# A longer row for each token of the feed-forward middle: 76 words in place of 64

## The chip, the cores and the metric

The kernel runs on one core of one Trainium2 chip. The metric is the time of one execution on the device in microseconds (us). TensorE is written PE in the rows, its weight loads PEld, VectorE DVE, ScalarE ACT, and SyncE, which issues the DMAs, SP.

## The reference

The input is x, 8 batches of 1024 tokens with 128 numbers each, all float32. Two residual steps follow each other:

```
x = x + layernorm(attention(layernorm(x)))     # 2 heads of 64, softmax over 1024 keys
x = x + layernorm(ffn(layernorm(x)))

# ffn: the batch's 1024x128 numbers are read as 128 rows of 1024 (32x32)
h = kmoe(x, W_up, A_up, B_up)        # 32x32 -> 64x64 for each row
h = gelu(h)
y = kmoe(h, W_down, A_down, B_down)  # 64x64 -> 32x32

# kmoe: logits = x @ W_router.T (64 experts), the best two, softmax of the two
#       out = sum over the two of prob * A[expert] @ xs @ B[expert].T
```

A "token" of the feed-forward part is thus a row of 1024 numbers, 128 of them in a batch, and its middle h is a 64x64 matrix. The second router multiplies all 4096 numbers of that middle with W_down, which gives 64 logits for each token.

## The kernel before, in words

One list of steps, `PROGRAM`, sets the order of the work on every engine. It goes through the 8 batches in turns. In a turn the feed-forward part of one batch is interleaved with the attention of the next batches, step by step, as the word list at the head of the file has it. Each engine walks the same list and does its own part of each step, and semaphores tie the engines together. The weights lie in SBUF throughout.

The names that matter here:

- `tok` is the tile that holds the middle h, and `hid` is the same memory seen as [q, g, p]: 128 partitions, 64 groups g, and 64 words p in each group. Before, a group's 64 words follow the last group's without a gap, so a step of one in g is 64 words or 256 bytes.
- `stage2` (L730) makes h on TensorE; VectorE adds the bias and writes it to `hid` (L562); ScalarE applies gelu in place (L374), in four pieces of 1024 words.
- `dlogits` (L742) is the second router. For each of the 64 columns p, TensorE takes as weights `hid[64h:64h+64, :, p]`, which is 64 words that lie one group apart, and as the moving operand `wdn[..., p, :]`, 64 words in a row. Two products for each p, one for each half h of the partitions; the results of even and odd p go to different halves of the output partitions, in two banks. The step comes in eight parts of eight columns: parts 0 to 3, then the attention step `scores` 14, then parts 4 to 7, then `scores` 15.
- `top2` of the second router (L436 and on) waits for the last part of `dlogits`; the picking of experts, the gathers (L597) and the products `dstage1` (L756) and `dstage2` (L773) come after it.
- `dstage1` and `dstage2` take weights from `hid` as well, but along a group: 64 or 32 words in a row. VectorE writes the result of `dstage1` back to `hid` (L567).
- `stage1` (L716) takes its weights from another tile, `xq`, 32 words with a step of 32 words, which is 128 bytes.

A float32 product is two matmul instructions with a weight load each, so that the 1024 products of `dlogits` over all batches (64 columns, 2 halves, 8 batches) are 2048 in the trace.

Of the kernel before, what the change touches and what calls it, by code (L numbers as in the profile page):

```python
# [16 lines left out]
P = 128  # L17
# [5 lines left out]
D1, F1 = 32, 64  # L23
G = P // 2
# [3 lines left out]
UNITS = HEADS * QH  # L28
KEYS = UNITS * T
RING = 8  # L30
EPS = 1e-5
RMS_FLOOR = 1e-16
EXP_TOP = 80.0
# [113 lines left out]
def build_program(nc, x, w_qkv, w_o, bo, ln_affine, gammas, gamma_cols, tables, w_up, w_down, bias_up, bias_down, scales, shape_consts, out):  # L147
    with ExitStack() as ctx:
        def sb(name, shape, dt=F32):
            return ctx.enter_context(nc.sbuf_tensor(name, shape, dt))  # L150
# [31 lines left out]
        qT = sb("qT", [P, N])  # L182
        pT = sb("pT", [P, RING, BANK])
        y = sb("y", [P, T, C])
# [6 lines left out]
        xq = sb("xq", [P, D1, Q])  # L191
        gb = sb("gb", [P, G * F1])
        ga = sb("ga", [P, G * F1])
        tok = sb("tok", [P, G * F1])
        ydn = sb("ydn", [P, T, C])
        up_b, up_t = gb[:, :].rearrange("q (g k p) -> q g k p", g=Q, k=2), gb[:, :].rearrange("q (g s p) -> q g s p", g=Q, s=2)
        up_a = ga[:, :].rearrange("q (s g p) -> q s g p", s=2, g=Q)
        dn_a, dn_b, hid = [a[:, :].rearrange("q (g p) -> q g p", g=G) for a in (gb, ga, tok)]
        stage = [a[:, 2048 * i:2048 * i + 2048] for a in (gb, ga) for i in range(2)]
        gamma_rows = tok[:, 0:2 * C].rearrange("p (k c) -> p k c", k=2)  # L200
        lg = sb("lg", [P, E])
# [94 lines left out]
        def _(act):  # L296
# [6 lines left out]
            for step, b, i in PROGRAM:  # L303
# [18 lines left out]
                elif step == "scores":  # L322
                    for h in range(HEADS):
                        n = KEYS * b + 2 * i + h
                        if n >= RING:
                            act.wait_ge(S["pv_filled"], n + 1 - RING)
                        act.wait_ge(S["scores_filled"], n + 1)
                        A.activation(pT[:, n % RING, :], banks[h][:, :], ACT.Exp, bias=shift[:, 0:1],  # L328
                                     scale=k_scale[b % 2][:, i % T, h:h + 1]).then_inc(S["probs_ready"], 1)
# [47 lines left out]
        def _(dve):  # L377
# [48 lines left out]
            def factors(step):  # L426
                a, c = (1.0 + EPS, EPS * EPS) if step == "norm1" else (1.0, EPS)
                chain.then(V.tensor_scalar(rv[:, 0:T], mv[:, NORM_SLOT[step], :, 1], a, c, ALU.mult, ALU.add))
                slot = NORM_SLOT[step]
                rsqrt(T, factor[:, slot, 0, :])  # L430
                V.scalar_tensor_tensor(out=factor[:, slot, 1, :], in0=mv[:, slot, :, 0], scalar=-1.0, in1=factor[:, slot, 0, :],
                                       op0=ALU.mult, op1=ALU.mult).then_inc(S[step + "_ready"], 1)
# [140 lines left out]
        def _(pe):  # L573
# [30 lines left out]
            for step, b, i in PROGRAM:  # L604
# [32 lines left out]
                elif step == "values":  # L637
# [4 lines left out]
                    for q in range(4):  # L642
                        for j in range(2):
                            last = M(banks[2 + h][G * j:G * j + G, VW * q:VW * q + VW], pT[:, i % RING, P * q + G * j:P * q + G * j + G],  # L644
                                     vv[b % 2][:, kt, h, :], start=(kt == 0 and q == 0), stop=(kt == T - 1 and q == 3))
# [179 lines left out]
```

## Time and profile before

| What | Value |
|---|---|
| Time, median of 3 runs | 890.55 us (887.78 to 893.08) |
| The profiled execution | 890.63 us, span 888.9 us |
| Mean granted clock of TensorE | 0.948 |
| TensorE busy (matmul) | 763.1 us, 86% of the span |
| TensorE matmuls, each with a weight load | 20,896 |
| TensorE weight loads | 560.9 us, 63% |
| VectorE busy | 654.2 us, 74% |
| ScalarE busy | 461.7 us, 52% |

The span is the time from the first to the last instruction of the profiled execution; the 1.7 us beside it lie around it. A row of a group of instructions gives how many there were, the time for which at least one of them ran, the mean duration of one, and the idle time of the engine before them with what ended it. Since matmuls are pipelined, the mean duration of one is far longer than the distance from one to the next, and that distance is read from the length of an uninterrupted piece. "issue" as a releaser means that the engine waited for nothing that the profile shows.

### The profile page before, as it was taken

The page shows a single profiled execution, that of the slowest core. Times are in us where ns is not written, and L with a number is a line of the kernel's source. Part 1 is how long each engine was busy: PE and PEld are TensorE (multiplying, and loading weights), DVE is VectorE, ACT ScalarE, POOL GpSimd, SP SyncE. Part 2 cuts the span into 40 slices and gives each one's busy share as a digit, 9 for nine tenths or more (in the row PEclk, how much of TensorE's full clock was granted, in tenths as well). Part 3 has the DMA queues.
Part 4 walks back from the last instruction along what each step waited for, and adds up shares of the span by engine and source line. Part 5 has one row for each costly group of instructions (what it writes and reads, how often), then busy time and mean ns, then how long its engine had stood idle before and what let it go on. Part 6 is the DMA issues. An engine that isn't in the chain of part 4 may idle for free.

```text
span 888.9 us, 45434 instructions
## 1 busy us (share of the span) xinstructions
PE 763.1 (86%) x20896; PEld 560.9 (63%) x20896; DVE 654.2 (74%) x1889; ACT 461.7 (52%) x905; POOL 0.2 (0%) x4
## 2 busy tenths in 40 slices
PE   3799898989999999989999999999798998857661
PEld 1356465866688657856677657866486657744661
DVE  3877696579968888579858986889657793878453
ACT  4475755537564756457554747475554635340321
POOL 0000000000000000000000000000000000000000
PEclk9799999999999999999999999999999999957875
DMA  9500000000000100010000000010000000000000
GB/s 226 180 2 1 26 2 4 3 8 23 4 4 4 51 3 5 3 52 3 5 3 26 29 3 4 4 52 3 3 4 27 4 4 4 4 26 3 4 27 24
DMA packets 4862, 19.22 MB, mean 22 GB/s; under 512 B 1089, under 2 KB 1601, under 8 KB 4033
## 3 DMA queue, kind: packets, MB, share of 16 engines
q1 hardware_dynamic: 4672, 16.32, 5.9%
q8 instruction: 164, 2.69, 1.3%
q14 instruction: 26, 0.20, 0.1%
HBM read 12.13 MB, written 4.19 MB: 18 GB/s over the span
## 4 chain that ended last, share of the span: by engine, by line
PE 67%; DVE 19%; issue 7%; ACT 5%; DMA 0%; ACTq 0%; DVEq 0%
PE bank L635 13%; PE bank L644 12%; PE ring L742 9%; PE ring L716 6%; PE ring L615 5%; PE ring L756 3%; PE ring L730 3%; DVE bn L420 3%; PE ring L601 3%; PE ring L773 3%; PE ring L597 3%; PE ring L657 2%; ACT y L366 1%; DVE mv L423 1%; PE ring L624 1%
## 5 line engine op out<-in xcount | busy, mean ns | idle before, releaser
L328 ACT ACTIVATE pT<-bank,shift,k_scale 128x512 f32<-128x512 f32 x256 | 185.2, 774 | 144.0 <-PE bank L635 142.9
L635 PE MATMUL bank<-qT,kT 64*128 64x512 f32 x512 | 166.7, 656 | 9.9 <-ACT pT L328 8.9
L644 PEld LDWEIGHTS bank<-vv,pT 128*64 128x64 f32 x4096 | 132.0, 138 | 55.4 <-issue 53.2
L644 PE MATMUL bank<-vv,pT 128*64 128x65 f32 x4096 | 149.9, 225 | 2.1 <-issue 1.0
L742 PEld LDWEIGHTS ring<-wdn,tok 64*64 64x64 f32 x2048 | 76.1, 246 | 8.8 <-issue 5.3
L742 PE MATMUL ring<-wdn,tok 64*64 64x64 f32 x2048 | 78.1, 309 | 2.8 <-ACT tok L374 2.7
L773 PEld LDWEIGHTS ring<-ga,tok 64*32 64x32 f32 x4096 | 45.9, 115 | 52.7 <-issue 51.1
L635 PEld LDWEIGHTS bank<-qT,kT 64*128 64x128 f32 x512 | 49.1, 188 | 45.1 <-ACT pT L328 28.9
L773 PE MATMUL ring<-ga,tok 64*32 64x32 f32 x4096 | 54.2, 204 | 25.3 <-issue 23.9
L716 PE MATMUL ring<-gb,xq 32*32 32x64 f32 x4096 | 55.9, 239 | 14.0 <-issue 10.5
L716 PEld LDWEIGHTS ring<-gb,xq 32*32 32x32 f32 x4096 | 50.1, 143 | 27.0 <-issue 18.1
L555 DVE STREAM_TRANSPOSE ga<-ring 128x512 f32<-128x512 f32 x64 | 66.1, 1078 | 0.0
L555 DVE STREAM_TRANSPOSE gb<-ring 128x512 f32<-128x512 f32 x64 | 61.0, 1052 | 0.5
L313 ACT ACTIVATE sq<-ring 128x256 f32<-128x256 f32 x64 | 25.2, 394 | 64.7 <-PE ring L615 64.5
L562 DVE TENSOR_TENSOR tok<-ring,bup 128x512 f32<-128x512 f32 x64 | 40.4, 684 | 21.7 <-PE ring L730 21.4
L558 DVE TENSOR_TENSOR gb<-ring,pb_up 128x512 f32<-128x512 f32 x64 | 41.2, 686 | 20.2 <-PE ring L716 18.8
L615 PE MATMUL ring<-wqkv,xnT 128*128 128x384 f32 x128 | 53.2, 534 | 0.9 <-ACT xnT L306 0.9
L374 ACT ACTIVATE tok<-tok 128x1024 f32<-128x1024 f32 x32 | 34.1, 1065 | 37.3 <-DVE tok L562 36.5
L436 DVE COPY lg<-ring 128x64 f32<-128x64 f32 x16 | 3.6, 225 | 65.9 <-PE ring L742 56.9
L567 DVE TENSOR_TENSOR tok<-ring,pb_dn 128x512 f32<-128x512 f32 x64 | 40.7, 685 | 9.4 <-PE ring L756 8.4
L730 PE MATMUL ring<-gb,ga 64*64 64x64 f32 x2048 | 36.8, 221 | 11.0 <-issue 9.8
L756 PE MATMUL ring<-gb,tok 64*64 64x64 f32 x2048 | 38.8, 221 | 8.1 <-issue 5.5
(120 smaller groups left out, 1084.8 us busy)
## 6 DMA issues: line engine op xcount, KB each, us to landing
xin<-in_x SPq DMA_DIRECT2D x8, 512.0 KB, 3.4
out<-ydn SPq DMA_DIRECT2D x8, 512.0 KB, 2.8
wdn<-in_w_down SPq DMA_DIRECT2D x1, 2048.0 KB, 22.9
gb<-in_a_up SPq DMA_DIRECT2D x2, 512.0 KB, 9.3
gb<-in_b_up SPq DMA_DIRECT2D x2, 512.0 KB, 12.7
ga<-in_a_down SPq DMA_DIRECT2D x2, 512.0 KB, 15.9
ga<-in_b_down SPq DMA_DIRECT2D x2, 512.0 KB, 19.2
bdn<-in_bias_down SPq DMA_DIRECT2D x1, 512.0 KB, 23.4
```

Of the source, the lines that this page charges most:

```text
L328: A.activation(pT[:, n % RING, :], banks[h][:, :], ACT.Exp, bias=shift[:, 0:1], scale=k_scale[b % 2][:, i % T, h:h + 1]).then_inc(S["probs ...
L555: V.transpose(to, filled(step, b, i).rearrange("q (p j) -> q p j", j=D1)).then_inc(S["ring_by_D"], 1)
L558: V.tensor_tensor(up_t[:, 8 * i:8 * i + 8, half, :], filled(step, b, 2 * i + half).rearrange("q (g p) -> q g p", g=8), pb_up[:, half, 8 * ...
L567: V.tensor_tensor(hid[:, g:g + 8, :].rearrange("q g (k o) -> q g k o", k=2), filled(step, b, 2 * i + half).rearrange("q (g k o) -> q g k o ...
L615: M(begin(step, b, i)[:, 0:3 * C], xnT[:, i * P:(i + 1) * P], wqkv[:, :], start=True, stop=True).then_inc(S["ring_filled"], 1)
L635: M(banks[h][:, :], kT[DH * h:DH * h + DH, kt * P:(kt + 1) * P], qT[DH * h:DH * h + DH, qh * BANK:(qh + 1) * BANK], start=True, stop=True) ...
L644: last = M(banks[2 + h][G * j:G * j + G, VW * q:VW * q + VW], pT[:, i % RING, P * q + G * j:P * q + G * j + G], vv[b % 2][:, kt, h, :], st ...
L716: last = M(pair[c % 2][to:to + Q, F1 * r:F1 * r + F1], xq[Q * c:Q * c + Q, :, 8 * i + r], up_b[Q * c:Q * c + Q, 8 * i + r, k, :], start=Tr ...
L730: last = M(pair[half][to:to + G, F1 * r:F1 * r + F1], up_a[G * h:G * h + G, half, 8 * i + r, :], up_t[G * h:G * h + G, 8 * i + r, half, :] ...
L742: last = M(ring_bank(step, b, p % 2)[to:to + G, 0:E], hid[G * h:G * h + G, :, p], wdn[G * h:G * h + G, p, :], start=(p < 2), stop=(p >= F1 ...
L756: last = M(pair[half][to:to + G, F1 * r:F1 * r + F1], hid[G * h:G * h + G, g, :], dn_a[G * h:G * h + G, g, :], start=True, stop=True)
L773: last = M(bank[Q * q:Q * q + Q, t % 16 * D1:t % 16 * D1 + D1], hid[G * h:G * h + G, g, k * D1:(k + 1) * D1], dn_b[G * h:G * h + G, turned ...
```

## The change

A constant of 76 is the length of a group in `tok`. The tile grows from 64x64 to 64x76 words on each partition, which is 3072 bytes more, and `hid` is the view of the first 64 words of each group. The step from a group to the next becomes 304 bytes. The list of steps, all waits and the number of instructions on each engine stay as they were; the instructions that write and read `hid` over several groups (L562, L374, L567) now see 64 words at a time with a gap of 12 words between, where they saw 512 or 1024 in a row. The tiles that are placed after `tok` move up by 3072 bytes.

```diff
+HID = 76
...
-        tok = sb("tok", [P, G * F1])
+        tok = sb("tok", [P, G * HID])
...
-        dn_a, dn_b, hid = [a[:, :].rearrange("q (g p) -> q g p", g=G) for a in (gb, ga, tok)]
+        dn_a, dn_b = [a[:, :].rearrange("q (g p) -> q g p", g=G) for a in (gb, ga)]
+        hid = tok[:, :].rearrange("q (g p) -> q g p", g=G)[:, :, 0:F1]
```

## Rows read from the trace of the kernel before

**Rows 1.** The page, chain that ended last: share of the span by line

```profile
PE bank L635 13%; PE bank L644 12%; PE ring L742 9%; PE ring L716 6%; PE ring L615 5%; PE ring L756 3%; PE ring L730 3%; DVE bn L420 3%; PE ring L601 3%; PE ring L773 3%; PE ring L597 3%; PE ring L657 2%; ACT y L366 1%; DVE mv L423 1%; PE ring L624 1%
```

**Rows 2.** Groups by line, TensorE: busy us, mean ns | idle before, releasers

```profile
L742 PE MATMUL ring<-wdn,tok 64*64 64x64 f32 x2048 | 78.1, 309 | 2.8 <-ACT tok L374 2.7
...
L756 PE MATMUL ring<-gb,tok 64*64 64x64 f32 x2048 | 38.8, 221 | 8.1 <-issue 5.5 <-DVE tok L567 1.6 <-DVE pb_dn L547 0.9
```

**Rows 3.** Timeline of TensorE, batch 0: start us, length us, instructions

```profile
124.85 1.64 PE L716 MATMUL ring<-gb,xq 32*32 32x64 f32 x128
...
150.97 2.10 PE L730 MATMUL ring<-gb,ga 64*64 64x64 f32 x128
...
155.79 4.91 PE L742 MATMUL ring<-wdn,tok 64*64 64x64 f32 x128
160.64 1.13 PE L635 MATMUL bank<-qT,kT 64*128 64x512 f32 x4
161.70 4.89 PE L742 MATMUL ring<-wdn,tok 64*64 64x64 f32 x128
...
188.08 0.76 PE L773 MATMUL ring<-ga,tok 64*32 64x32 f32 x64
```

**Rows 4.** Single lines, their weight loads: duration ns min/median/max

```profile
L742 PEld LDWEIGHTS ring<-wdn,tok x2048: 211/248/254, 155.8 to 838.6; 64*64 64x64 f32 x187
L756 PEld LDWEIGHTS ring<-gb,tok x2048: 129/135/135, 177.7 to 857.0; 64*64 64x64 f32 x187
L773 PEld LDWEIGHTS ring<-ga,tok x4096: 102/109/156, 188.1 to 872.9; 64*32 64x32 f32 x196
...
L716 PEld LDWEIGHTS ring<-gb,xq x4096: 126/144/173, 124.9 to 818.9; 32*32 32x32 f32 x196
```

**Rows 5.** Stretches of dlogits and ahead of it: length, busy (count) by engine, clock, DMA

```profile
155.79:160.64 4.85, 4.84 (x129) 4.78 (x129) 2.35 (x8) 2.73 (x3) 0.00 (x0) 1.00 0.02 3
...
150.97:155.79 4.82, 4.71 (x184) 3.74 (x180) 3.87 (x11) 3.54 (x7) 0.00 (x0) 1.00 0.02 3
```

**Rows 6.** The page, DMA queues: packets, MB, share of 16 engines' span

```profile
q8 instruction: 164, 2.69, 1.3%
```

**Rows 7.** Timeline of the last batch, TensorE's dense stretches

```profile
829.42 9.54 PE L742 MATMUL ring<-wdn,tok 64*64 64x64 f32 x256 [2.66 <-ACT tok L374]
...
861.66 1.93 PE L773 MATMUL ring<-ga,tok 64*32 64x32 f32 x128 [1.75 <-issue]
...
865.13 1.93 PE L773 MATMUL ring<-ga,tok 64*32 64x32 f32 x128 [1.54 <-issue]
...
869.15 1.93 PE L773 MATMUL ring<-ga,tok 64*32 64x32 f32 x128 [2.09 <-issue]
...
872.90 0.31 PE L773 MATMUL ring<-ga,tok 64*32 64x32 f32 x2 [1.81 <-issue]
```

**Rows 8.** Waits of VectorE for dlogits: us in all, times, longest; and one

```profile
DVE lg L436 <- PE ring L742: 56.9, 8, 9.9
...
263.26 0.23 DVE L436 COPY lg<-ring 128x64 f32<-128x64 f32 x1 [6.04 <-PE ring L742]
```

**Rows 9.** Groups by line, ScalarE and VectorE, that write runs with gaps or none

```profile
L374 ACT ACTIVATE tok<-tok 128x1024 f32<-128x1024 f32 x32 | 34.1, 1065 | 37.3 <-DVE tok L562 36.5
L301 ACT ACTIVATE qk<-ring 128x256 f32<-128x256 f32 x64 | 25.2, 394 | 0.0
L301 ACT ACTIVATE vv<-ring 128x128 f32<-128x128 f32 x64 | 19.3, 301 | 0.0
L301 ACT ACTIVATE xnT<-ring 128x512 f32<-128x512 f32 x8 | 4.7, 593 | 0.0
...
L558 DVE TENSOR_TENSOR gb<-ring,pb_up 128x512 f32<-128x512 f32 x64 | 41.2, 686 | 20.2 <-PE ring L716 18.8
L562 DVE TENSOR_TENSOR tok<-ring,bup 128x512 f32<-128x512 f32 x64 | 40.4, 684 | 21.7 <-PE ring L730 21.4
```

**Rows 10.** Timeline of ScalarE, batch 0: the exponentials of scores 13

```profile
157.06 1.47 ACT L328 ACTIVATE pT<-bank,shift,k_scale 128x512 f32<-128x512 f32 x2
```

## The prediction

> **What bounds the kernel now.** I read the chain of work that ended last first. TensorE's lines lead it, and the router's products of the second layer (L742) are its third largest entry with 9% of the span [rows 1]. The groups by line say that this is nearly all of their work: 2048 matmuls, 78.1 us busy, 2.8 us idle ahead of them [rows 2]. So what these products gain or lose goes to the end of the program almost one to one, unless something else is late instead.
>
> The timeline then shows their speed. A turn has two uninterrupted pieces of 128 matmuls in 4.91 and 4.89 us [rows 3]. L730, of the same shape (64x64 weights, 64 columns moving, four quarters of the array in turn), has 128 in 2.10 us [rows 3]. Without the latency of the last one (0.31 and 0.22 us) that is 36 ns from one to the next against 14.7 ns. Both ran at the full granted clock, 1.00, which is 2.4 GHz [rows 5], so the clock isn't the difference. The weight loads are: the median one of L742 took 248 ns, of L756 with equal shape 135 ns [rows 4]. L742 takes its weights with a step of 256 bytes, L756 and L730 take them in a row. A second difference remains: L742 adds 32 products into the same place, L756 and L730 do not add.
>
> **The change part by part.** No instruction is added, removed or moved on any engine. Four things change.
>
> First, the weight loads of L742. Their new speed stands nowhere in this trace, so I bound it. On the good side they load as fast as words in a row: 14.7 ns from one matmul to the next, where the moving columns limit. On the bad side they cost what they cost now, 36 ns, because every column still lies far from the last. Beyond that end, a dearer load, I know no row; the rival on the slow side takes it in. The nearest row for a third step is L716, with a step of 128 bytes: its median load of 32 columns took 144 ns, against 109 ns for L773's 32 in a row, so 35 ns or 1.1 ns for each column; at 256 bytes it is (248 - 135) / 64 = 1.8 ns [rows 4]. From one matmul to the next L716 has (1.64 - 0.22) / 128 = 11.1 ns (the tail of L756 taken for its own) for 32 columns, 0.35 ns each, and L742 36 / 64 = 0.56 ns each [rows 3]. By both readings twice the step costs 1.6 times as much, and I read this as follows, which is a guess at a mechanism and no row: a larger power of two as the step brings the reads back to the same part of the memory more often. 304 bytes is 19 times 16, an odd multiple, and would spread them. I take the good end.
>
> The Trainium skill speaks against this. Its page Advanced Engine Details and Errata, section Memory Cachelines, says that SBUF is read in lines of 16 bytes, that two hits on a line are needed to hide the access, and that a new line for each access costs. By that rule 304 is as bad as 256 and the first term is 0. The trace agrees that a step is dear, and its two steps don't cost the same for each column. Its page TensorE: Matmul & The Clock Gate, section LDWEIGHTS, gives a load's time by the number of columns alone; by that the term would be 0 as well, but here equal column counts took 248 and 135 ns.
>
> The raw gain at the good end: 14 pieces of 128 in turns 0 to 6 go from 4.9 to 2.1 us, 14 x 2.8 = 39.2 us; the last turn's one piece of 256 goes from 9.54 us [rows 7] to 256 x 14.7 ns + 0.2 = 4.0 us, 5.5 us. Together 44.7 us.
>
> Second, what is late next on TensorE: its own instructions. They arrive in packets, 164 of them with 2.69 MB [rows 6], 16.4 KB each; at 64 bytes an instruction (an estimate: 2.69 MB over the 2 x 20,896 matmuls and loads of the page) one packet holds 128 matmuls with their loads. In the last stretch of L773 the engine stops for "issue" after every 128 matmuls; the restarts lie 3.47, 4.02 and 3.75 us apart, 1.93 us of it work [rows 7]. So 128 matmuls cannot pass in less than about 3.75 us, however fast they are. L742 at 4.9 us never met that floor; at 2.1 us it does. In each of seven turns the two pieces and the four matmuls of scores between them (1.06 us) hold one whole packet: 124 of L742 and 4 of scores, 5.5 us now, 2.9 us without the floor, 3.75 with it: 0.85 us lost. The packet ahead of it shares its matmuls with stage2, scores and values. Half and half it would be 64 x 36 = 2.3 us and 1.7 us for the others (4.82 us for the 180 of them ahead of the first piece, 27 ns each [rows 5]); of 4.0 us the floor lets 0.25 go, not 1.4: 1.1 us lost. The packet behind shares its matmuls with the choice of the experts, in which TensorE waits for VectorE again and again by the list of steps, and I let it lose nothing. So 7 x 1.95 = 13.7 us are given back, and of the last turn's 5.5 us between 2.0 (two packets at 3.75) and all come; I take 3.0. Net 39.2 - 13.7 + 3.0 = 28.5 us. How the packets fall on the pieces differs by turn; where no packet ahead met the floor, 7.7 us of this would come back.
>
> Third, the other engines in that window. ScalarE has the exponentials of scores 13 done at 158.5 us [rows 10], 2.7 us after the first piece starts, so scores 14 would wait some 0.5 us for them; the floor on instructions covers that wait, since it holds the same packet. VectorE waits 6 us or more for the last product of a batch in the turns from the second on, 56.9 us over eight turns [rows 8]; 4 us a turn less is still within it, so VectorE doesn't become late.
>
> Fourth, `hid` with gaps. VectorE's writes: L558 already writes runs of 64 words with gaps and takes 686 ns, L562 without gaps 684 [rows 9]: nothing. ScalarE: 512 and 256 words take 593 and 394 ns, which leads to 294 for 128; its write of two runs with a gap (vv) takes 301, 7 ns more for a run more [rows 9]. Gelu goes from 2 runs to 16, at most 14 x 7 = 100 ns each; only the last of a batch ends at L742's start, so 0.8 us on the path and 3 us at most for all 32. I take 0.8. L756 and L773 still read words in a row, from starts that are multiples of 16 bytes: nothing, with the price of the opposite below.
>
> Sum: 890.6 us for the profiled execution, less 28.5, plus 0.8, gives 862.9. That execution stands 0.1 us above the median of the runs, which needs no correction. I say 862, since the floor's part ahead of the pieces was taken at its full price.
>
> **The rivals.** Partial gain: the conflict goes, but a price for each new line stays. At 26 ns from one matmul to the next, about halfway, the raw gain is 2048 x 10 ns = 20.5 us; the whole packet (4.3 us) stays above the floor, the one ahead of it (3.4 us) gives back 0.35 us seven times and the last turn 0.8 us, and the time is 890.6 - 17.2 + 0.8 = 874. For it: L716's step of 128 bytes isn't free. Against it: nothing but the two readings that point to the step.
>
> No change: any step that changes the line costs the same, or the adding into one place is what holds L742. For it: if one counts by the 32 or 64 partitions that share their reads, L716 takes 2 x 32 columns in 8 x 11.1 = 89 ns, 1.4 ns each, and L742 2 x 64 in 4 x 36 = 144 ns, 1.1 ns each, so the smaller step is no cheaper. Against it: the two loads' medians. Time 890, 887 to 893 with gelu's price.
>
> Slower: rows of 304 bytes no longer start on multiples of 256 or 64. If SBUF gave 64 bytes at a time, 64 words would touch 5 such pieces for 4 in three of four groups, some 20% of the load. L756, at 14.7 ns, would go to 17.5: 2048 x 2.8 = 5.7 us; gelu's 3 us come to it. With no gain in L742 that is 899 us. It decides where L742 gains less than 9 us, which is 4.3 ns a matmul. Against it: vv's rows begin every 260 bytes and L644 streams them at full speed, but as the moving operand, not as weights.
>
> **How the numbers follow.** What this kernel's measurement can tell from no change is about 0.5%, 4.5 us. Good end with the floor 0.40 (854 to 868), partial 0.18 (868 to 886), no change 0.30, slower 0.12. Faster is the first two, 0.58. The range has to hold the first three for 8 of 10: from 850, where the floor takes only a few us (the raw 44.7 would give 847), to 894. The likeliest case alone has 854 to 868, the floor's price and its return.
>
> **What would show it.** Right: the median load of L742 near 135 ns, its pieces of 128 near 2.1 us or broken by "issue" stops with 3.5 to 4 us from stop to stop; VectorE's wait of 56.9 us down to some 30; L756, L773, L562 and L567 as before, gelu within 100 ns. A load near 190 ns and pieces near 3.6 us is the partial case; 248 and 4.9 is no change, with the step not the cause. If pieces shrink to 2.1 us without stops, the floor was wrong and the time nears 847.

## The result, and the profile after

The changed kernel takes 884.5 us, the median of 20 runs (879.98 to 889.69); the kernel before takes 888.65 us in 20 runs taken beside it. The ratio is 0.9949, with a 95% interval from 0.9932 to 0.9966: it is faster, by 3 to 6 us. The forecast was 862 us. Ratios are of fast runs alone and not the quotients of the medians beside them; five of the 21 runs of the kernel before that were taken with the later experiments (893.34 us in the median) were slow, 899 to 902 us.

The page of the changed kernel, its chain that ended last (lines below the constant have moved down by two, so that L742 is now L744):

```profile
PE bank L637 13%; PE bank L646 11%; PE ring L744 8%; PE ring L718 6%; PE ring L617 5%; DVE bn L422 4%; PE ring L758 4%; PE ring L732 3%; PE ring L603 3%; PE ring L599 3%; PE ring L775 2%; PE ring L659 2%; ACT y L368 2%; ACT pT L330 2%; DVE mv L425 1%
```

The router's products fall from 9% to 8% of the span, against [rows 1]. The groups by line of the same run show the same, and that gelu and VectorE's writes are untouched (1067 and 685 ns, against 1065 and 684 in [rows 9]):

```profile
L744 PE MATMUL ring<-wdn,tok 64*64 64x64 f32 x2048 | 72.6, 299 | 2.6 <-ACT tok L376 2.5
L758 PE MATMUL ring<-gb,tok 64*64 64x64 f32 x2048 | 39.0, 223 | 8.5 <-issue 6.1 <-DVE tok L569 1.4 <-DVE pb_dn L549 0.7
...
L376 ACT ACTIVATE tok<-tok 128x1024 f32<-128x1024 f32 x32 | 34.1, 1067 | 35.7 <-DVE tok L564 35.1
...
L564 DVE TENSOR_TENSOR tok<-ring,bup 128x512 f32<-128x512 f32 x64 | 40.5, 685 | 18.8 <-PE ring L732 18.3
```

TensorE's timeline of batch 0, the weight loads of the router's line, and VectorE's wait for it:

```profile
157.22 4.55 PE L744 MATMUL ring<-wdn,tok 64*64 64x64 f32 x128
161.70 1.13 PE L637 MATMUL bank<-qT,kT 64*128 64x512 f32 x4
162.76 4.55 PE L744 MATMUL ring<-wdn,tok 64*64 64x64 f32 x128
```

```profile
L744 PEld LDWEIGHTS ring<-wdn,tok x2048: 204/233/236, 157.2 to 833.2; 64*64 64x64 f32 x187
L758 PEld LDWEIGHTS ring<-gb,tok x2048: 129/135/228, 178.4 to 850.6; 64*64 64x64 f32 x187
```

```profile
DVE lg L438 <- PE ring L744: 51.6, 8, 9.0
```

A piece of 128 takes 4.55 us where it took 4.9 [rows 3], a load 233 ns where it took 248 [rows 4]. From one matmul to the next (the piece less the last matmul's own duration, over 127) that is 33.5 ns in place of 36.2. 2048 x 2.7 ns is 5.5 us, the 78.1 us of [rows 2] become 72.6, VectorE's wait of [rows 8] shrinks by 5.3 us, and 4 to 4.5 us of this reach the end of the program. So the gain comes from the place the prediction named, and it is an eighth of the 21.4 ns hoped for. Three questions follow: what holds these loads, why 76 helps so little, and whether a real gain here would have reached the end.

### The profile page after: what moved, and what is told of

It is laid out like the page before. It is cut to its first block, busy times and chain, and to the rows that moved or that the text cites. A ratio compares the mean times of both kernels' runs of the same rounds, so it can differ in the third digit from the quotient of the medians.

```text
span 882.5 us, 45434 instructions
## 1 busy us (share of the span) xinstructions
PE 762.2 (86%) x20896; PEld 558.6 (63%) x20896; DVE 653.4 (74%) x1889; ACT 462.1 (52%) x905; POOL 0.2 (0%) x4
## 4 chain that ended last, share of the span: by engine, by line
PE 66%; DVE 20%; issue 7%; ACT 6%; DMA 0%; ACTq 0%; DVEq 0%
PE bank L637 13%; PE bank L646 11%; PE ring L744 8%; PE ring L718 6%; PE ring L617 5%; DVE bn L422 4%; PE ring L758 4%; PE ring L732 3%; PE ring L603 3%; PE ring L599 3%; PE ring L775 2%; PE ring L659 2%; ACT y L368 2%; ACT pT L330 2%; DVE mv L425 1%
## 5 line engine op out<-in xcount | busy, mean ns | idle before, releaser
L637 PE MATMUL bank<-qT,kT 64*128 64x512 f32 x512 | 168.6, 660 | 9.9 <-ACT pT L330 8.9
L744 PEld LDWEIGHTS ring<-wdn,tok 64*64 64x64 f32 x2048 | 70.5, 234 | 8.7 <-issue 5.3
L744 PE MATMUL ring<-wdn,tok 64*64 64x64 f32 x2048 | 72.6, 299 | 2.6 <-ACT tok L376 2.5
L376 ACT ACTIVATE tok<-tok 128x1024 f32<-128x1024 f32 x32 | 34.1, 1067 | 35.7 <-DVE tok L564 35.1
```

Of the source, the lines that this page charges most:

```text
L637: M(banks[h][:, :], kT[DH * h:DH * h + DH, kt * P:(kt + 1) * P], qT[DH * h:DH * h + DH, qh * BANK:(qh + 1) * BANK], start=True, stop=True) ...
L744: last = M(ring_bank(step, b, p % 2)[to:to + G, 0:E], hid[G * h:G * h + G, :, p], wdn[G * h:G * h + G, p, :], start=(p < 2), stop=(p >= F1 ...
```

## The experiments

The first three kernels give the router's products of each batch another form, so that one run holds eight measurements. All pieces of 128 that are compared below ran at a granted clock of 1.00. `READ` lists the step in words and the form of each batch, and `column(p, s)` is a view of 64 words of `tok` that lie s words apart:

```diff
-                            to = G * (h ^ p % 2)
-                            last = M(ring_bank(step, b, p % 2)[to:to + G, 0:E], hid[G * h:G * h + G, :, p], wdn[G * h:G * h + G, p, :],
-                                     start=(p < 2), stop=(p >= F1 - 2))
+                            to = G * h if "two" in kind else G * (h ^ p % 2)
+                            w = column((p + 32) % F1 if "apart" in kind and p % 2 else p, s)[G * h:G * h + G, :]
+                            m = wdn[G * h:G * h + G, p, :]
+                            if "swap" in kind:
+                                w, m = m, w
+                            last = M(ring_bank(step, b, p % 2)[to:to + G, 0:E], w, m,
+                                     start=(p < 2 or "alone" in kind), stop=(p >= F1 - 2 or "alone" in kind))
```

**Small steps.** Expected:

> The router's products of batches 0 to 7 take their 64 weight columns with steps of 1, 2, 4, 8, 16, 32, 64 and 64 words, from the places in tok that the step reaches, so that only the last two compute the router. Rows of 64 words as in the kernel before. Theory 1 (a column that lies in another 16-byte line than the last costs a read of its own, whatever the step): a piece of 128 matmuls takes 2.1 us or an instruction-bound 3.75 us at step 1, something between at step 2, and 4.5 to 4.9 us alike at steps 4 to 64. Theory 2 (it is the power of two): the piece grows with each doubling, 4.9 us only at step 64, and at step 4 or 8 it is near 2.1 us. Theory 3 (the adding of 32 products into one place limits, the loads wait for it): 4.5 to 4.9 us at every step, 1 included.

TensorE's timeline, the first piece of batches 0 to 6 (batch 1 has a stop in it, and its second part is shown too):

```profile
156.49 2.09 PE L754 MATMUL ring<-wdn,tok 64*64 64x64 f32 x128
...
248.04 1.54 PE L754 MATMUL ring<-wdn,tok 64*64 64x64 f32 x85
250.08 0.93 PE L754 MATMUL ring<-wdn,tok 64*64 64x64 f32 x43 [0.50 <-issue]
...
340.04 4.06 PE L754 MATMUL ring<-wdn,tok 64*64 64x64 f32 x128
...
440.65 4.10 PE L754 MATMUL ring<-wdn,tok 64*64 64x64 f32 x128
...
537.06 3.95 PE L754 MATMUL ring<-wdn,tok 64*64 64x64 f32 x128
...
635.62 4.24 PE L754 MATMUL ring<-wdn,tok 64*64 64x64 f32 x128
...
730.38 4.91 PE L754 MATMUL ring<-wdn,tok 64*64 64x64 f32 x128
```

A step of 1 word runs at full speed, 2.09 us, and a step of 2 words nearly so: 85 matmuls in 1.54 us are 15.7 ns each, against 14.8, and the rest of its loss is the stop for "issue". From 2 words to 4, that is from 8 bytes to 16, the time doubles, and then it stays: 4.06, 4.10, 3.95, 4.24 us at 4, 8, 16, 32 words. Theory 1 holds for most of the price, though its 4.5 to 4.9 us was too high for steps of 4 to 32, and theory 3, the adding, falls. The second doubling that theory 2 asked for isn't there; only the last step to 64 words adds 0.7 us.

**Large steps.** Expected:

> The tile tok has 8192 words, rows stay 64 words long for all other work, and the router's products of batches 0 to 7 take their weights with steps of 65, 66, 68, 72, 80, 96, 128 and 76 words (260, 264, 272, 288, 320, 384, 512, 304 bytes), so that none computes the router. Theory 1 (a read for each line, whatever the step): all seven first pieces within 0.1 us of 4.55 us, with 128 perhaps at 4.9. Theory 2 (power of two): some of the odd multiples (68, 65) far below 4.55 us, toward 2.1; 96 above 72 and 80; 128 at or above 4.9. The last batch runs by itself; its one piece of 256 at step 76 should take 8.8 us where the kernel before took 9.54 at step 64.

The first pieces of batches 0 to 6, steps of 65, 66, 68, 72, 80, 96 and 128 words:

```profile
157.12 4.00 PE L755 MATMUL ring<-wdn,tok 64*64 64x64 f32 x128
...
252.09 4.19 PE L755 MATMUL ring<-wdn,tok 64*64 64x64 f32 x128
...
349.00 4.02 PE L755 MATMUL ring<-wdn,tok 64*64 64x64 f32 x128
...
442.33 4.10 PE L755 MATMUL ring<-wdn,tok 64*64 64x64 f32 x128
...
537.09 3.89 PE L755 MATMUL ring<-wdn,tok 64*64 64x64 f32 x128
...
635.19 4.26 PE L755 MATMUL ring<-wdn,tok 64*64 64x64 f32 x128
...
731.75 4.92 PE L755 MATMUL ring<-wdn,tok 64*64 64x64 f32 x128
```

No step comes near 2.1 us, so the theory that an odd multiple frees the loads falls here. But theory 1 wasn't right that all agree with 76: every other longer row save 128 is better, 80 by 0.66 us. And the times repeat those of the small steps that are 64 words smaller: 72 as 8 (4.10 both), 80 as 16 (3.89 and 3.95), 96 as 32 (4.26 and 4.24), 68 as 4 (4.02 and 4.06), 128 as 64. The last batch's piece of 256 at step 76 took the 8.88 us that it takes in the changed kernel (8.8 expected).

**Forms.** Expected:

> Rows of 64 words as before; the router's products of the batches differ in form and only the last computes the router. Batch 0: step 64, each product starts its place anew instead of adding. Batch 1: step 1, adding. Batch 2: step 64, the two halves of the partitions always go to the same half of the output, so two quarters of the array work and not four. Batch 3: the same with step 1. Batch 4: operands exchanged, W_down as weights in a row and the middle as moving operand with step 64. Batch 5: exchanged, moving operand with step 1. Batch 6: step 64, odd columns taken 32 columns away from the even ones. Batch 7: as before. Piece of 128: if the adding limits, batch 0 falls from 4.9 to about 2.1 us and batch 1 stays at 4.9; if the weights' step limits, batch 0 stays at 4.9 and batch 1 falls to 2.1 (or 3.75 where instructions arrive late). If each quarter loads its own weights at its own pace, batch 2 doubles to about 9.5 us; if a half of the partitions is what limits, it stays at 4.9 us. Batch 3: 58.7 ns for each product of a quarter, so 3.75 us. Batch 4 shows what a step costs the moving operand: 2.1 to 3.75 us if nothing, 4.9 us or more if the same. Batch 6: below 4.9 us only if neighbours in one line hinder each other.

Batches 0, 2, 4, 5 and 6, first pieces: no adding at step 64; two quarters; operands exchanged at step 64; exchanged at step 1; odd columns 32 away:

```profile
154.64 4.90 PE L754 MATMUL ring<-wdn,tok 64*64 64x64 f32 x128
...
343.66 7.33 PE L754 MATMUL ring<-wdn,tok 64*64 64x64 f32 x128
...
542.53 4.86 PE L754 MATMUL ring<-tok,wdn 64*64 64x64 f32 x128
...
642.66 2.10 PE L754 MATMUL ring<-tok,wdn 64*64 64x64 f32 x128
...
734.55 3.83 PE L754 MATMUL ring<-wdn,tok 64*64 64x64 f32 x128
```

Without adding the piece is as long as with it, 4.90 us. As the moving operand the step costs the same, 4.86 us against 2.10. Batch 1, adding at step 1, loses only what its two stops for "issue" take (0.5 and 0.4 us), and batch 3, two quarters at step 1, has the expected 29.4 ns. With two quarters at work, one for each half of the partitions, a matmul takes 55.6 ns, so that each quarter gets a load every 111 ns; with four quarters at 36.2 ns it gets one every 4 x 36.2 = 145 ns. So neither of my two cases came out: a quarter alone has its own pace, and a second one on the same partitions slows it by 30%. If that second one reads 32 words away, the slowing is gone (28.0 ns, a load every 112 ns); no other distance was tried.

**All weights in a row.** Every batch with `(1, "")` in `READ`. Expected:

> All router products of all batches take 64 words in a row as weights (step 1), so that the router's result is another. If the weights' step is what holds these products, the pieces of 128 go to 2.1 us or to about 3.75 us with stops where the instructions arrive late, and the whole time falls by the 28 us of the prediction's sum, to 855 to 868 us. If there were no such floor, by 40 us or more, to 850 or less. If the adding limits, 884 to 890 us.

It took 858.1 us against 891.9, ratio 0.9623 (0.957 to 0.9675): 34 us faster. TensorE's timeline, batches 2, 6 and 7 (L642 is `scores` 14 in this file):

```profile
343.56 2.10 PE L754 MATMUL ring<-wdn,tok 64*64 64x64 f32 x128
345.58 1.78 PE L642 MATMUL bank<-qT,kT 64*128 64x512 f32 x4
347.29 2.09 PE L754 MATMUL ring<-wdn,tok 64*64 64x64 f32 x128
...
713.88 1.86 PE L754 MATMUL ring<-wdn,tok 64*64 64x64 f32 x112
717.39 0.46 PE L754 MATMUL ring<-wdn,tok 64*64 64x64 f32 x16 [1.64 <-issue]
...
798.31 5.41 PE L754 MATMUL ring<-wdn,tok 64*64 64x64 f32 x256 [2.66 <-ACT tok L381]
```

In some turns the pieces run through, in others they stop for "issue", and the raw 2048 x 21.4 ns = 43.8 us shrink to 34. The path from these products to the end of the program is as the prediction had it: added up over the batches, the stretches from the first router product to the last are 34.6 us shorter.

The trace also says where the other 10 us stay. The stops take some 6 us, in batches 1, 4 and 6, with 0.2 in batch 5. In batches 0, 2, 3 and 5 `scores` 14 comes too early for ScalarE's exponentials, and its four matmuls last 1.78 us in place of 1.13, 2.6 us in all. And the last batch's piece takes 5.41 us where the prediction's sum has 4.0 without the floor: behind TensorE's idle 2.66 us, its granted clock fell to 0.50 (1.2 GHz), and there the words in a row come every 26.7 ns, not every 14.8. Columns that lie 256 bytes apart don't slow with it. In the kernel before, the last batch has 36.2 ns from one matmul to the next at 0.50 and 35.9 at 1.00. Each row below is a stretch of 64 matmuls at the low clock, which is the third number from the end, the kernel before first:

```profile
831.82:834.13 2.31, 2.31 (x72) 2.31 (x72) 0.00 (x0) 1.75 (x3) 0.00 (x0) 0.50 0.00 0
799.22:800.93 1.71, 1.71 (x75) 1.71 (x72) 0.20 (x2) 1.44 (x4) 0.00 (x0) 0.50 0.03 10
```

**The reads alone.** Rows of 64 words, and step 76 for the router's reads only. Expected:

> tok has 4864 words and rows stay 64 words long for all that writes and reads the middle; only the router's products take their weights with a step of 76 words, from the places which that reaches, so that their result isn't the router's. If the whole of the change's 0.5% comes from these reads: pieces of 128 at 4.55 us (33.5 ns a matmul) and the ratio of the change, 0.995 (0.993 to 0.997). If rows of 76 words also cost something elsewhere (gelu, the writes, the products of the later stages), this kernel is faster than the changed one, below 0.993.

888.74 us against 893.34, ratio 0.9973 (0.9945 to 1.000), pieces of 4.55 us. The intervals of this and of the change overlap from 0.9945 to 0.9966, and this kernel is not the faster one. So nothing shows a cost of the longer rows elsewhere, and the reads are enough for the gain, within what can be measured; by its time alone this kernel is hardly told from the kernel before.

**Rows of 80 words.** Expected:

```diff
-HID = 76
+HID = 80
```

> The changed kernel with rows of 80 words (320 bytes) in place of 76; computes the reference. Theory from the step readings (a step that changes the line costs 28 ns a matmul, and up to 8 more by where the step stands against 256 bytes): pieces of 128 at 3.85 us, 28.6 ns a matmul, 2048 x 7.6 = 15.6 us less, of which the floor on instructions takes 2 us, so 13 us or a ratio of 0.985 (0.982 to 0.988). If it is not the step's remainder but the length of the row that tells (longer rows cost elsewhere), 0.99 or more.

879.45 us against 893.34, ratio 0.9827 (0.9782 to 0.9871), pieces of 3.92 us. As the step readings said, the gain is some three times that of 76, and it lies in the range expected.

**Odd columns in another order.** Rows of 64 words, no other change. Expected:

```diff
                     for p in range(8 * i, 8 * i + 8):
+                        at = (p + 32) % F1 if p % 2 else p
                         for h in range(2):
...
-                            last = M(ring_bank(step, b, p % 2)[to:to + G, 0:E], hid[G * h:G * h + G, :, p], wdn[G * h:G * h + G, p, :],
+                            last = M(ring_bank(step, b, p % 2)[to:to + G, 0:E], hid[G * h:G * h + G, :, at], wdn[G * h:G * h + G, at, :],
```

> The kernel before, rows of 64 words, with the router's odd columns taken in another order: where it took column p it now takes p + 32 (modulo 64) for odd p, in both operands, so that the two quarters of the array which read the same partitions do not read neighbouring words; computes the reference, with the sum in another order. Theory (the two weight streams of a half of the partitions meet at one place when their addresses agree modulo 256 bytes but for a few bytes): pieces at 3.75 us, 28 ns a matmul, 2048 x 8.2 = 16.8 us less, 2 us back to the floor on instructions, ratio 0.983 (0.980 to 0.987). If the step of 256 bytes costs by itself, 1.0.

875.93 us against 893.34, ratio 0.9782 (0.9726 to 0.9837). Of the kernels that leave nothing out this has the lowest median, though its interval overlaps that of 80 words, and it has the layout of the kernel before. The ratio is a little below the 0.983 expected: the 2 us for the floor weren't lost, and the router's stretches are 17 us shorter over the batches. Its batch 1:

```profile
250.51 3.83 PE L743 MATMUL ring<-wdn,tok 64*64 64x64 f32 x128
```

**The middle kept both ways.**

```diff
-                    A.activation(both, both, ACT.Gelu).then_inc(S["gelu_ready"], 1)
+                    A.activation(across[:, :, :].rearrange("q p (s g) -> q s g p", s=2)[:, :, 8 * i:8 * i + 8, :], both, ACT.Gelu).then_inc(S["gelu_ready"], 1)
...
+                        last = nc.gpsimd.tensor_copy(hid[:, g:g + 8, :].rearrange("q g p -> q p g"), across[:, :, g:g + 8])
...
-                            last = M(ring_bank(step, b, p % 2)[to:to + G, 0:E], hid[G * h:G * h + G, :, p], wdn[G * h:G * h + G, p, :],
+                            last = M(ring_bank(step, b, p % 2)[to:to + G, 0:E], across[G * h:G * h + G, p, :], wdn[G * h:G * h + G, p, :],
```

> The middle is kept twice: ScalarE's gelu writes it with the groups side by side, so that the router's products take 64 words in a row as weights, and GpSimd, idle before, copies it back into tok for the later stages; computes the reference. If ScalarE writes with a step as fast as in a row and GpSimd's four copies fit into the some 16 us between gelu and the first use of tok: the time of the kernel with all weights in a row, 855 to 862 us, ratio 0.96 to 0.967. If ScalarE's writes with a step take longer (they stand ahead of the router), each 0.25 us more on the last of four costs 2 us in all; if GpSimd needs over 16 us a batch, TensorE waits for it and the gain goes, ratio near 1 or above.

886.19 us, ratio 0.9906 (0.9863 to 0.995). The router's pieces run at 2.1 us, but most of the gain goes elsewhere. The timeline of batch 1, ScalarE, GpSimd, VectorE and TensorE:

```profile
251.74 5.71 ACT L375 ACTIVATE across<-tok 128x1024 f32<-128x1024 f32 x3
...
253.89 5.85 POOL L580 COPY tok<-across 128x512 f32<-128x512 f32 x6 [1.27 <-ACT across L375]
254.43 5.33 DVE L429 TENSOR_SCALAR rv<-mv 128x8 f32<-128x8 f32 x1
...
257.50 2.10 PE L753 MATMUL ring<-wdn,across 64*64 64x64 f32 x128 [1.69 <-ACT across L375]
```

The groups by line, over the whole run:

```profile
L375 ACT ACTIVATE across<-tok 128x1024 f32<-128x1024 f32 x32 | 61.8, 2041 | 24.9 <-DVE tok L563 24.8
L753 PE MATMUL ring<-wdn,across 64*64 64x64 f32 x2048 | 36.6, 230 | 14.1 <-ACT across L375 13.9 <-issue 0.2
L429 DVE TENSOR_SCALAR rv<-mv 128x8 f32<-128x8 f32 x32 | 28.8, 901 | 0.9
```

Gelu with a written step takes twice as long, 2041 ns on the mean of 32 (1065 in [rows 9]), and the router waits for it, 13.9 us in place of 2.7 [rows 2]: the second case of what was expected. And a small instruction of VectorE lasts 5.33 us, until GpSimd's six copies of 1.1 us are done; of its 32 executions seven take 1.0 to 5.3 us and the others some 170 ns, which makes 28.8 us for the group. The Trainium skill, page SBUF — State Buffer, section Who interferes with whom, says that VectorE and GpSimd share a pair of ports, that tensor_scalar is one of VectorE's instructions that can take the pair, and that the engine that comes second is fully blocked for the other's whole instruction. That row agrees in kind, but VectorE waits there for a row of copies and not for one, and no run shows that the ports are the cause.

**The remainder of the step.** Expected:

> tok has 8960 words, rows stay 64 words long for all other work; the router's products of batches 0 to 5 take their weights with steps of 12, 140, 48, 112, 52 and 116 words, batch 6 with 76 words and odd columns 32 columns away, batch 7 with 76 words and the two halves always to the same half of the output (two quarters of the array); none computes the router. Theory (above the price of a new line only the step modulo 64 words, 256 bytes, counts): steps 12 and 140 (both 12 modulo 64, as 76 is) take 33.5 ns a matmul, pieces of 4.55 us; 48 and 112 agree within 0.3 ns, as do 52 and 116; batch 7 takes 55.6 ns, as step 64 did in that form, since with one weight stream on each half there is nobody to meet; batch 6 lies between 28.0 and 33.5 ns. If the distance in memory counts and not its remainder, 12 and 140 differ by more than 1 ns from each other or from 33.5.

First pieces of batches 0, 1, 2, 3 and 6, and the piece of 256 of batch 7:

```profile
156.69 4.55 PE L755 MATMUL ring<-wdn,tok 64*64 64x64 f32 x128
...
252.06 4.55 PE L755 MATMUL ring<-wdn,tok 64*64 64x64 f32 x128
...
347.53 3.83 PE L755 MATMUL ring<-wdn,tok 64*64 64x64 f32 x128
...
441.18 3.83 PE L755 MATMUL ring<-wdn,tok 64*64 64x64 f32 x128
...
732.45 4.55 PE L755 MATMUL ring<-wdn,tok 64*64 64x64 f32 x128
...
819.38 17.50 PE L755 MATMUL ring<-wdn,tok 64*64 64x64 f32 x256 [2.66 <-ACT tok L381]
```

Among steps of 4 words and more, only the step modulo 64 words counts: 12 and 140 agree, 48 and 112, and so do 52 and 116 (28.5 and 28.4 ns a matmul), and 12 has exactly the price of 76. (Below 4 words it isn't so: 65 words take 29.3 ns, 1 word 14.8.) But batch 7 missed: with one quarter on each half, step 76 takes 67 ns a matmul and not 55.6. Nor does it help at 76 to read 32 words away (4.55 us). So the price of 76 isn't that of meeting the other quarter, which was my theory up to here. The first half of this last piece ran at a mean granted clock of 0.63, the second at 1.00, with the same distance, 67.4 and 67.0 ns.

**One quarter on each half.** Expected:

> tok has 8192 words, rows stay 64 words long for all other work; in all batches the two halves of the partitions go to the same half of the output, so that each half feeds one quarter of the array alone, and the steps are 72, 76, 80, 96, 32, 128, 68 and 64 words; none computes the router. Theory 1 (each load has a price of its own by its step, which the other quarter doesn't change, and only steps of a whole 256 bytes suffer from the neighbour): twice the time of the form with four quarters, 60.2 ns a matmul at 72, 67 at 76, 57.2 at 80, 62.8 at 96, 62 at 32, 59 at 68, but 55.6 at 128 and 64 in place of 72.4. Theory 2 (the price above 55.6 ns is that of meeting the other quarter's reads, and 76 is an exception): 55.6 ns at all but 76.

Batches 0, 1, 2, 4, 5 and 6, the steps 72, 76, 80, 32, 128 and 68, first pieces:

```profile
158.44 7.90 PE L755 MATMUL ring<-wdn,tok 64*64 64x64 f32 x128
...
261.12 8.86 PE L755 MATMUL ring<-wdn,tok 64*64 64x64 f32 x128
...
365.39 7.30 PE L755 MATMUL ring<-wdn,tok 64*64 64x64 f32 x128
...
571.35 7.37 PE L755 MATMUL ring<-wdn,tok 64*64 64x64 f32 x128
...
676.86 7.34 PE L755 MATMUL ring<-wdn,tok 64*64 64x64 f32 x128
...
778.14 7.82 PE L755 MATMUL ring<-wdn,tok 64*64 64x64 f32 x128
```

Neither theory holds alone: there are two prices. Some steps have one of their own, with nobody beside them: 76 most of all (67.4 ns), then 72 and 68 (60.1 and 59.4); 80, 96, 32, 128 and 64 have none (55.4 to 55.9; 96 and 64 are batches 3 and 7, not shown). Others are free alone and dear with a neighbour: 32 and 96 a little (31 ns with four quarters, where 28 would be half of 56), 64 and 128 a lot (36.2). The change left the dearest step of the second kind for the dearest of the first kind, of all that were tried.

## Why the prediction was wrong

The step that failed is the first of the change part by part, "I take the good end": that at 304 bytes the weights load as fast as words in a row, 14.7 ns from one matmul to the next. They went to 33.5, and the term of 44.7 us in the sum measured 5.5. The runs put this in its place:

| Part of the time from one matmul to the next | ns | Shown by |
|---|---|---|
| as in a row, step 1 | 14.8 | small steps, batch 0 |
| any step of 16 bytes or more, at best | +13.2, to 28.0 | step 48 and 112, and 64 with the odd columns 32 away |
| the neighbour's reads at a step of 256 bytes | +8.2, to 36.2 | 55.6 ns (2 x 27.8) with one quarter on each half; 28.0 when the neighbour reads 32 words away |
| at step 76, the step's own price in place of the neighbour's | 28.0 + 5.5 = 33.5 | 67.4 ns (2 x 33.7) with one quarter on each half |

Only the 8.2 ns were there to be gained by any length of row that was tried, and 76 gets 2.7 of them.

What misled me was the comparison of steps of 128 and 256 bytes on two products of different shapes, [rows 3, 4], which gave a factor of 1.6. At equal shape, steps of 32 and 64 words take 31 and 36.2 ns, and of what lies above 14.8 that is a factor of 1.3, with the larger part there at 16 bytes already. L716 could not show this: it has one step only. The rule I had set against the change, of the page Advanced Engine Details and Errata, section Memory Cachelines in the Trainium skill, is the one that held for most of the price: two hits on a line of 16 bytes are needed. The runs agree, with steps of 2 words at nearly full speed and of 4 words at half. By that rule alone the change would give nothing; the measured 0.5% is the difference of the two other prices in the table, for which it has no number.

The second doubt, that the adding into one place holds L742, was the wrong one: 4.90 us without it.

The step on the instructions was right in kind and too dear. With all weights in a row the stops appear, and some 10 us of the raw gain don't arrive (43.8 less 34), where the prediction gave back 13.7 and 2.5. Of these 10 us the stops are only some 6, in four of the seven turns. In that trace the packets of the instruction queue start at least 3.3 us apart, where the sum took 3.75, and the stops of 1.35 and 1.64 us in batches 4 and 6 end 1.4 us after a packet has landed. At 33.5 ns the floor plays no part.

The step on the other engines was right for the changed kernel: nothing else became late, and VectorE's wait shrank by about what TensorE gained. With all weights in a row the wait of `scores` 14 for the exponentials, which the floor was to cover, did come, 0.65 us in each of four turns. The step on `hid` with gaps was right, with gelu at 1067 ns against a forecast of up to 100 more; the 0.8 us set down for it did not come.

Of the rivals, "slower" had its price from products that read along a row, and they kept 39.0 us (38.8 in [rows 2]). "No change" was nearest by its point, 890 us (887 to 893) against 884.5, and its first ground, that any step that changes the line costs the same, is most of what was found. "Partial gain" has 884.5 in its band of 868 to 886, but by its mechanism 874: it put the line's price at 26 ns, which is close to the 28.0 that the best step has, and credited 76 with it. That the whole range, 850 to 894, holds the result is owed to these two rivals; the likeliest case, 854 to 868, does not.

## What to carry to other kernels

In these products (64x64 quarters, 4-byte words, full clock) weights whose neighbours lie 16 bytes or more apart cost about twice those that lie in a row, and none of the row lengths tried changed that; steps of 4 and 8 bytes did. The moving operand paid as much at 256 bytes, the one step tried on it. Above that, the step modulo 256 bytes decides: try a few lengths, since 320 gave here three times what 304 gave, and try another order of the reads first, since that cost no memory and gave at least as much. A price that is worked out from two steps needs them on the same product.

## What was not expected of the hardware

- A step of 256 bytes with two quarters of the array reading neighbouring words slows a quarter from a load every 111 ns to one every 145, and reading 32 words apart takes this away at once.
- With one quarter on each half, 304 bytes is dearer than 256, 67.4 against 55.6 ns, as are 272 and 288 (59.4 and 60.1), while 320 isn't (55.4). Which part of the memory meets which is not shown; the runs give the times by the step's remainder and no more, and I have no mechanism for the own price of 48 bytes.
- The price of a step doesn't follow TensorE's granted clock: at a step of 256 bytes it is 36.2 ns from one matmul to the next at 0.50 and 35.9 at 1.00, where words in a row take 26.7 and 14.8.
- The moving operand pays for a step as the weights do, 4.86 us for a piece at 64 words against 2.10 in a row.
- Gelu on ScalarE takes 2041 ns for 1024 words when it writes them with a step of 256 bytes, against 1065 in a row.
